# Second layer's attention: heads in two column tiles, v straight from x, arguments and scores one head ahead

### What is the reference?

```python
xz = x @ W_up                                  # x: the normed residual
x_mlstm, z = jnp.split(xz, 2, axis=-1)         # 288 + 288
xc = silu(causal_depthwise_conv(x_mlstm, conv_w) + conv_b)
q, k, v = xc @ Wq, xc @ Wk, x_mlstm @ Wv       # v comes from the half before the convolution
ig, fg = concat(q, k, v) @ (Wi, Wf) + (bi, bf)
D = jnp.exp(log_D - max_log_D)                 # causal decay per head
C = (q_h @ (k_h / sqrt(36)).T) * D
normalizer = jnp.maximum(abs(C.sum(-1)), jnp.exp(-max_log_D)) + 1e-6
h = (C / normalizer) @ v_h
h = (h - mean(h)) / sqrt(var(h) + 1e-5) * norm_w   # per head
out = ((h + skip * xc) * silu(z)) @ W_down
```

### Which lines change?

- `attend` takes two heads at once. The stationary operand is 64 columns per head (36 channels of v, their sum, a one for the sum of weights, zeros) and the two heads write rows 0 to 63 and 64 to 127 of the bank, with their matmuls alternating. It runs four times per batch in place of eight; ScalarE copies four banks of 128 rows in place of three of 111, and 8 transposes of 128 rows turn them back in place of 6 of 111.
- v is x times a product `W_up[:, :288] @ Wv`, made once at the stage's start and split into high and low parts, with a column of sums for each head. Per tile it is 2 x 3 fp32r matmuls of 296 columns, in place of 3 float32 ones of 288. x's high and low parts are kept until v is done. The weight `wup_turned` is a new load.
- The head norm takes the mean from the column of sums and centres the raw outputs; the normalizer enters through its square and a scale. VectorE copies v in 2 instructions in place of 6.
- TensorE issues arguments and scores of head h+1 ahead of the side tasks of head h.

```diff
@@ v, on TensorE
-                        at = CONV_K - 1 + t * P
+                        tok = slice(t * P, (t + 1) * P)
+                        for k in range(KD):
+                            last = matmul_split(pe, bank[:, 0:MH * VW], (x_high[:, k, tok], x_low[:, k, tok]),
+                                                (wv_high[:, k, :], wv_low[:, k, :]),
+                                                start=(k == 0), stop=(k == KD - 1))
+                    last.then_inc(v_done, 1)
+
+                def make_value_weights():
+
+                    for k in range(KD):
                         for i in range(KI):
-                            last = pe.matmul(bank[:, 0:INNER], xm[:, s, i, at:at + P], m.wv[:, i, :],
+                            last = pe.matmul((ps1, po)[k][0:C, 0:INNER], m.wup_turned[:, i, k * C:(k + 1) * C], m.wv[:, i, :],
                                              start=(i == 0), stop=(i == KI - 1))
-                    last.then_inc(v_done, 1)
+                    last.then_inc(wv_made, 1)
@@ attend, and TensorE's order of heads
-                def attend(b, s, hd):
-                    g = hd // MGH
-                    pe.wait_ge(weighted, MH * b + hd + 1)
-                    if hd % MGH == 0:
-                        over(pe, o_copied, MG * b + g)
-                    end = hd % MGH == MGH - 1 or hd == MH - 1
-                    va = v_diag[:, s, :, hd * MOUT:(hd + 1) * MOUT]
-                    pe.matmul(po[0:MOUT, 0:T], va[:, 0, :], ct[:, hd % 3, 0:T], start=(hd % MGH == 0), stop=False,
-                              skip_group_check=True)
-                    pe.matmul(po[0:MOUT, P:T], va[:, 1, :], ct[:, hd % 3, T:TRI], start=False, stop=end,
-                              skip_group_check=True).then_inc(summed, 1)
+                def attend(b, s, p):
+                    pe.wait_ge(weighted, MH * b + 2 * p + 2)
+                    over(pe, o_copied, PAIRS * b + p)
+                    for t, (at, first) in enumerate(((0, 0), (T, P))):
+                        for j in range(2):
+                            hd = 2 * p + j
+                            ins = pe.matmul(po[j * VCOL:(j + 1) * VCOL, first:T], v_cols[:, s, t, hd, :],
+                                            ct[:, hd % 4, at:at + T - first], start=(t == 0), stop=(t == TT - 1),
+                                            skip_group_check=True)
+                            if t == TT - 1:
+                                ins.then_inc(summed, 1)
...
+                    argue(b, s, 0)
+                    score(b, s, 0)
                     for hd in range(MH):
-                        argue(b, s, hd)
-                        score(b, s, hd)
-                        if hd >= 2:
-                            attend(b, s, hd - 2)
+                        if hd + 1 < MH:
+                            argue(b, s, hd + 1)
+                            score(b, s, hd + 1)
+                        if hd in (2, 4, 6):
+                            attend(b, s, hd // 2 - 1)
...
-                    attend(b, s, MH - 2)
-                    attend(b, s, MH - 1)
+                    attend(b, s, PAIRS - 1)
@@ turn_out
-                        for g in range(MG):
-                            last = pe.transpose(bank[:, g * MOUT:(g + 1) * MOUT], ot[:, s, g, t * P:(t + 1) * P],
-                                                m.ident[0:MOUT, 0:MOUT])
+                        for p in range(PAIRS):
+                            last = pe.transpose(bank[:, p * P:(p + 1) * P], ot[:, s, p, t * P:(t + 1) * P], m.ident[:, :])
@@ ScalarE
+                def copy_value_weights():
+                    act.wait_ge(wv_made, 1)
+                    for k, bank in enumerate((ps1, po)):
+                        last = act.activation(wv_all[:, k, :, 0:MD], bank[0:C, 0:INNER].rearrange("p (i w) -> p i w", w=MD),
+                                              ACT.Copy)
+                    last.then_inc(wv_copied, 1)
+                    act.wait_ge(wv_summed, 1)
+                    act.activation(wv_high[:, :, :], wv_all[:, :, :, :].rearrange("p k i w -> p k (i w)"),
+                                   ACT.Copy).then_inc(wv_raised, 1)
...
-                    over(act, up_done, 3 * b)
+                    over(act, v_done, b)
                     act.wait_ge(norm.turned, b + 1)
                     act.activation(x_high[:, :, :], pair(misc, C), ACT.Copy).then_inc(x_raised, 1)
@@ late, on VectorE, first batch
                     lower_weights(1, 3)
+                    dve.wait_ge(wv_copied, 1)
+                    for k in range(KD):
+                        last = dve.tensor_reduce(wv_all[:, k, :, MD], wv_all[:, k, :, 0:MD], AX_X, ALU.add)
+                    last.then_inc(wv_summed, 1)
+                    dve.wait_ge(wv_raised, 1)
+                    dve.tensor_tensor(wv_low[:, :, :], wv_all[:, :, :, :].rearrange("p k i w -> p k (i w)"), wv_high[:, :, :],
+                                      ALU.subtract).then_inc(wv_split, 1)
                     lower_xconv(b, s)
@@ VectorE, main
-                        over(dve, summed, n - 2)
-                        dve.tensor_tensor(ct[:, hd % 3, :], pscore[hd % 2][:, 0:TRI], decay[:, hd % 3, :],
+                        over(dve, summed, n - 2 - hd % 2)
+                        dve.tensor_tensor(ct[:, hd % 4, :], pscore[hd % 2][:, 0:TRI], decay[:, hd % 3, :],
                                           ALU.mult).then_inc(weighted, 1)
@@ head_stats and head_center on VectorE
+                    for t in range(TT):
+                        st.mark(dve.tensor_scalar(mean[:, t, :], raw[t][:, :, MD], -1.0 / MD, None, ALU.mult))
...
+                        dve.tensor_tensor(hc[:, t, :, :], raw[t][:, :, 0:MD], wide(mean[:, t, :], 2, MD), ALU.add)
...
+                    st.mark(dve.tensor_tensor(rden2[:, :], rden[:, :], rden[:, :], ALU.mult))
```

More of the change, by code:

```diff
@@ L40 @@
 GR = MGH * MD
-MOUT = GR + MGH
-MSTEP = MOUT + MD
+VW, VCOL = MD + 1, 64
+PAIRS = MH // 2
 CONV_K = 4
@@ L1067, in mlstm @@
         qm = sb("qm", [GR, 2, MH, T])
-        v_diag = sb("v_diag", [P, 2, TT, MH * MOUT + MOUT + 1])
+        v_cols = sb("v_cols", [P, 2, TT, MH, VCOL])
+        wv_high = sb("wv_high", [C, KD, MH * VW], F32R)
+        wv_low = sb("wv_low", [C, KD, MH * VW], F32R)
+        wv_all = sb("wv_all", [C, KD, MH, VW])
         gw = sb("gw", [C, 2, KI, GATE_W])
@@ L1083, in mlstm @@
         decay = sb("decay", [P, 3, TRI])
[L1084 to L1093, removed]
+        ct = sb("ct", [P, 4, TRI])
+        ot = sb("ot", [P, 2, PAIRS, T])
+        den = sb("den", [P, TT, MH])
+        mean = sb("mean", [P, TT, MH])
+        rden = sb("rden", [P, TT * MH])
+        rden2 = sb("rden2", [P, TT * MH])
+        hc = sb("hc", [P, TT, MH, MD])
+        hsq = sb("hsq", [P, TT, MH, MD])
+        hsum = sb("hsum", [P, TT * MH])
+        hvar = sb("hvar", [P, TT * MH])
+        hrstd = sb("hrstd", [P, TT * MH])
+        hscale = sb("hscale", [P, TT * MH])
         hln = sb("hln", [P, TT, INNER])
@@ L1139, in mlstm @@
         head_var = sem("ml_head_var")
-        head_rstd = sem("ml_head_rstd")
+        head_root = sem("ml_head_root")
+        head_scaled = sem("ml_head_scale_ready")
+        wv_made = sem("ml_value_weights_made")
+        wv_copied = sem("ml_value_weights_copied")
+        wv_summed = sem("ml_value_weights_summed")
+        wv_raised = sem("ml_value_weights_high_ready")
+        wv_split = sem("ml_value_weights_split")
         hln_ready = sem("ml_head_norm_ready")
@@ L1147, in mlstm @@
         CONV, GATE, HEAD, OUTS = KI * CONV_K, 10, 13, KI
+        SETUP = 8
         to_split = ((m.wup[:, :, :], wup_high[:, :, :], wup_low[:, :, :]),
@@ L1151, in mlstm @@
                     (m.wk[:, :, :], wqk_high[:, 1, :, :], wqk_low[:, 1, :, :]))
[L1153 to L1158, removed]
         with nc.Block() as block:
@@ L1167, in _ @@
                 norm.pool(pool, 0, 0)
-                pool.memset(v_diag[:, :, :, :], 0.0).then_inc(setup, 1)
-                pool.wait_ge(setup, 5)
                 for s in range(2):
-                    for t in range(TT):
-                        for g in range(MG):
-                            pool.memset(diag(v_diag[:, s, t, :], g, GR, 1), 1.0).then_inc(setup, 1)
+                    pool.memset(v_cols[:, s, :, :, VW + 1:VCOL], 0.0).then_inc(setup, 1)
+                    pool.memset(v_cols[:, s, :, :, VW:VW + 1], 1.0).then_inc(setup, 1)
                 m.wait_load(pool, 3)
@@ L1201, in back @@
                     pool.wait_ge(head_var, b + 1)
-                    pool.tensor_tensor(hrstd[:, :], hvar[:, :], m.neg_half[:, 0:TT * 9], ALU.pow).then_inc(head_rstd, 1)
+                    pool.tensor_tensor(hrstd[:, :], hvar[:, :], m.neg_half[:, 0:TT * MH], ALU.pow).then_inc(head_root, 1)
+                    pool.wait_ge(head_root, b + 1)
+                    pool.tensor_tensor(hscale[:, :], hrstd[:, :], rden[:, :], ALU.mult).then_inc(head_scaled, 1)
                 def main(b, s, nxt, ahead, prev):
```

(92 more changed lines are left out.)

### What does the profiler show before the change?

One profiled execution on the slowest core, in us unless ns is written; L12 is line 12 of the kernel. 1 busy time (PEld: TensorE's weight loads), 2 busy tenths in 40 slices (PEclk: granted clock), 3 DMA queues, 4 the chain that ended last, 5 costly groups with the idle time before them and its releaser, 6 DMA issues. The chain is left out here.

```text
span 1024.1 us, 19407 instructions
## 1 busy us (share of the span) xinstructions
PE 889.1 (87%) x6454; PEld 793.4 (77%) x6454; DVE 669.2 (65%) x1717; ACT 442.6 (43%) x903; POOL 222.2 (22%) x234
## 2 busy tenths in 40 slices
PE   3469887799999958899999999946999799999994
PEld 2346555799999956788889888735878699999994
DVE  2447665766666555477878787745666577887771
ACT  2346655433333325555664566412201245555551
POOL 4511110200000020213222312311000134444542
PEclk9668889799999978899999999985689899999998
DMA  3983550000000000000000000003400256666751
GB/s 97 281 194 98 111 125 15 2 1 1 2 0 0 1 0 1 2 1 1 2 1 1 0 0 1 2 0 80 135 17 24 93 179 203 201 215 225 227 168 15
DMA packets 28373, 69.67 MB, mean 68 GB/s; under 512 B 7962, under 2 KB 20026, under 8 KB 25914
## 3 DMA queue, kind: packets, MB, share of 16 engines
q1 hardware_dynamic: 21402, 60.77, 19.6%
q0 software_dynamic: 6912, 8.13, 4.0%
HBM read 57.75 MB, written 11.14 MB: 67 GB/s over the span
## 5 line engine op out<-in xcount | busy, mean ns | idle before, releaser
L637 DVE SCALAR_TENSOR_TENSOR ta_sq<-ta_sq,causal 128x512 f32<-128x512 f32 x96 | 66.6, 707 | 51.2 <-ACT ta_sq L546 49.5
L183 POOL TENSOR_TENSOR rstd<-vareps,neg_half 128x2 f32<-128x2 f32 x32 | 23.3, 728 | 322.3 <-DVE vareps L161 322.2
L546 ACT ACTIVATE ta_sq<-bank 128x512 f32<-128x512 f32 x96 | 56.3, 599 | 64.8 <-PE bank L440 64.5
L2017 POOL DMA_INDIRECT out<-ec_y,ec_ids x32 | 54.3, 1697 | 93.0 <-ACT ec_y L2269 88.1
L1000 DVE SCALAR_TENSOR_TENSOR h<-bank,re_comb,h 128x192 f32<-128x192 f32 (+1 forms) x128 | 47.5, 413 | 40.7 <-PE bank L823 39.2
L2169 PE MATMUL bank<-ec_wd,ec_act_e 128*128 128x192 f32 x384 | 70.2, 326 | 0.0
L440 PE MATMUL bank<-ta_qs,ta_ks 96*128 96x256 bf16 x192 | 40.2, 309 | 33.0 <-DMA ta_ks<-qk_parts 28.6
L2448 DVE TENSOR_TENSOR ec_wgu_low<-ec_wgu,ec_wgu_high 128x512 fp32r<-128x512 f32 x96 | 66.3, 694 | 2.8
L879 ACT ACTIVATE re_relu<-bank 128x512 f32<-128x512 f32 x56 | 33.4, 596 | 78.3 <-PE bank L785 78.1
L2156 PE MATMUL bank<-ec_xgt_high,ec_wgu_high 128*128 128x256 f32 x192 | 60.4, 315 | 2.4 <-DVE ec_xgt_high L2454 2.4
L2169 PEld LDWEIGHTS bank<-ec_wd,ec_act_e 128*128 128x128 f32 x384 | 61.8, 190 | 0.0
(11 more groups left out here) (273 smaller groups left out, 2741.5 us busy)
## 6 DMA issues: line engine op xcount, KB each, us to landing
ec_wgu<-in_wgu SPq DMA_DIRECT2D x16, 1536.0 KB, 7.7
ec_wd<-in_wd SPq DMA_DIRECT2D x16, 576.0 KB, 3.7
qk_parts<-ta_parts SPq DMA_DIRECT2D x8, 576.0 KB, 3.0
ta_ks<-qk_parts SPq DMA_DIRECT2D x48, 96.0 KB, 4.5
ta_qs<-qk_parts SPq DMA_DIRECT2D x8, 288.0 KB, 3.8
w<-in_w SPq DMA_DIRECT2D x1, 1792.0 KB, 7.7
w<-in_w SPq DMA_DIRECT2D x1, 1728.0 KB, 11.7
ta_qs<-qk_parts SPq DMA_DIRECT2D x8, 192.0 KB, 4.2
```

Of the source, the lines that this page charges most:

```text
L546: act.activation(sq[:, (AJ * s + hd) % NSQ, :, :], pscore[hd % 2][:, :].rearrange("p (t n) -> p t n", t=TT), ACT.Square, bias=1.0, scale=0 ...
L637: dve.scalar_tensor_tensor(out=one, in0=one, scalar=1.0, in1=m.causal[:, :, :], op0=ALU.add, op1=ALU.mult).then_inc(weighted, 1)
L2017: pool.indirect_dma_start(out[:, :], bass.IndirectOffsetOnAxis(ap=ids[:, s, t:t + 1], axis=0), y[:, s, t, :], None, compute_op=ALU.add).th ...
```

### How long did it take before?

| what | value |
|---|---|
| time, median of 3 runs | 1022.31 us (1021.03 to 1025.35) |
| profiled execution | 1025.92 us, span 1024.1 us |
| PE busy | 889.1 us (87%) |
| PE weight loads busy | 793.4 us (77%) |
| DVE busy | 669.2 us (65%) |
| ACT busy | 442.6 us (43%) |
| mean granted TensorE clock | 0.914 |

### Did it help?

Change in run time: +3.8%.

| | before | after |
|---|---|---|
| median | 1022.1 us | 1062.57 us (1059.99 to 1063.33) |
| ratio | | 1.0383, 95% interval 1.036 to 1.0407 |
| profiled span | 1024.1 us | 1061.2 us |

The change makes the kernel 40 us slower. The forecast was 1011 us, with 1020 as its upper bound.

The account below looks back on a forecast made before the run. TensorE was taken to bound full batches, busy 31.60 of 32 us, until VectorE's products take over. Terms -11 - 7 + 1.6 + 3 + 4 made about -10, a little more from the shorter head norm: 1011 us, range 1001 to 1020.

Parts of the forecast that it names:

- bind TensorE one product closer to VectorE: Arguments and scores issued one head ahead: at most 0.4 us of idle gained, 0.5 us a batch lost, 3 us in all.
- way to the other side: Column tiles do not overlap and TensorE waits for VectorE's products: 1026 us; chance of slower 0.06.
- v -11: New fp32r v on TensorE: 1.5 us in place of 2.91 us a batch, 11 us off over eight.
- changes of tile shape +6.4: Switching TensorE to another tile shape: eight changes cost about 0.8 us a batch.
- transposes +1.6: Two more transposes on TensorE give back about 0.2 us a batch, 1.6 us in all.
- waits +12: In the slower case, TensorE waits about 1.5 us more per batch for VectorE's products.
- chain at the start +4: First batch: a chain between TensorE, ScalarE and VectorE, to end before the convolution is activated, costs about 4 us.
- Work taken from TensorE there should come off the span: In full batches TensorE sets the time, so saved work shortens the span until VectorE's chain of products takes over.
- v and the tiles alone: Savings on TensorE: 11 us from v and 7 us from the column tiles, shape changes included.
- partial overlap: Two column tiles on TensorE overlap in part: about 1.7 us off a batch, not 2.6, before shape changes.

### Why was the prediction wrong?

**The main cause is TensorE's new order of heads.** With the old order put back and the column tiles, v from x and the new head norm kept, the kernel took 1016.8 us in place of 1062.6 us; with the new order alone in the kernel before it took 1091.3 us. Scores of head h+1 need the bank that VectorE frees with product h-1 (its product of decay and scores for head h-1). Put ahead of TensorE's side tasks, they hold those tasks back until VectorE has come that far, and VectorE itself waits for the side tasks. The gate projection started 2.35 us ahead of product 2 before and 1.5 us behind its start after; from product 2 to product 4 VectorE took 11.3 us in place of 7.6 us (all by the traces). The other changes along the batch nearly cancel: 1.1 us more from product 5 to 7, 1.3 us less from product 1 to 2. The distance of two batches (from one product to the same one of the next batch) went from 34.3 us to 38.0 and 38.8 us where the clock held.

**The prediction named this cost and sized it some fifteen times too small.** It said that arguments and scores ahead "bind TensorE one product closer to VectorE" and counted 0.5 us a batch, 3 us in all, in a sum that came to 1011 us. The measured price of the order, beside the rest of the change, is 46 us. The step that failed is that a wait was costed as a short pause of TensorE. Between VectorE's products 1 and 2 lie a head norm on VectorE and 4.9 us of ScalarE's side tasks, two of them table loads of 1.28 us (582.28 to 587.19 us after, as long as before), and what stands behind such a wait in TensorE's queue is late for everyone. The forecast's way to the other side, 1026 us, had the same fault: it let TensorE wait 1.5 us more in each batch, and the batches moved apart by 4 us. Its sum is wrong besides. By its own terms (v -11, changes of tile shape +6.4, transposes +1.6, waits +12, chain at the start +4) it gives +13 and not +4, still far from +40.

**The clock was left out.** Before, the granted clock was 1.00 in every full batch. After, it fell to half speed (1.2 GHz) six times for 3 to 7 us, each time at or within some 2 us behind a wait of TensorE: five times one of 1.65 to 2.54 us, once two of 1.15 and 0.77 us. With matmuls of no use put into the waits at heads 3 and 6 the kernel took 1047.0 us, 15.5 us less, and four of the six falls were gone. By the traces 12.3 us of that lie in this stage, and the rest in the last one, where the two kernels do the same work. So of the 40 us at least 12 are clock, and the rest is the longer chain, about 4 us in each of 7 distances, less the 6 us that the rest of the change gains.

**"Work taken from TensorE there should come off the span" was wrong too, and this was the first step of the sum.** TensorE was busy 31.6 of 32 us, and that was read as the limit. But a second chain of nearly the same length was hidden below it; by the traces it goes through ScalarE and VectorE and back to TensorE's side tasks. Once TensorE's work became some 3 us shorter per batch, the batches with the old order stayed 34.1 to 35.2 us apart. TensorE computing v twice, 1.6 us more in each batch, moved the time from 1016.8 to 1020.3 us, and not by the 12 us that a TensorE limit would give. So even without the harmful order the change came out as -6 us, where the sum had -18 us for v and the tiles alone, and by the traces what this stage gained was gained in its first and last batches and not in the full ones. Leaving out one tap of the convolution (1.2 us a batch on VectorE) gained nothing (1021.8 us, in part behind falls of the clock): VectorE only waited longer for ScalarE's exponential of head 2, 2.6 us. Which piece of it would have to be shortened first was not tried, nor which of the two limits held in the kernel before.

**The terms of TensorE's work were near.** v was put at 1.5 us in place of 2.91 us; the trace after gives 610.12 - 608.37 = 1.75 us:

```profile
608.37 0.43 PE L121 MATMUL bank<-ml_wv_high,ml_x_high 96*128 96x296 f32 x1
...
610.12 0.28 PE L1379 MATMUL bank<-ml_parts,pick_head 96*128 96x256 bf16 x1
```

The tiles were put at partial overlap, 0.87 us for two heads. They overlap fully: a pair takes 612.01 - 611.21 = 0.80 us, changes of tile shape included, where two heads took 1.30 us:

```profile
610.90 0.38 PE L1393 MATMUL bank<-ml_qm,ml_kT 108*128 108x128 f32 x2
611.21 0.87 PE L1402 MATMUL bank<-ml_ct,ml_v_cols 128*64 128x256 f32 x8
612.01 0.64 PE L192 MATMUL bank<-ident,xn 128*96 128x128 f32 x4
```

**The chain at the stage's start cost nothing.** It was put at 4 us. The first argument of the stage starts at 422.3 us in both traces.

### What carries over to other kernels?

Work issued ahead in an in-order queue is only free if it does not itself wait: look at what the early instruction waits for, and at who waits for what stands behind it. An engine that is busy 99% of the time shows that it is a limit, not that it is the only one; follow one batch round through all engines and compare the length of that chain with the busy time, before counting saved work in full. Watch the granted clock behind waits of TensorE, and fill them once as a test: here that took 15 us off a loss of 40.

### What did the runs show of the hardware?

- Two column tiles of 64 columns run side by side in float32 too, though each product is two instructions on the same tile and only every second pair of neighbours is on different tiles. With the old order, eight such instructions, which one after the other would need 1.30 us by the rows of the kernel before, took 562.18 - 561.48 = 0.70 us:

```profile
561.48 0.87 PE L1402 MATMUL bank<-ml_ct,ml_v_cols 128*64 128x256 f32 x8
562.18 1.46 PE L1256 MATMUL bank<-ml_xconv,ml_gw 96*40 96x256 f32 x6
```

The Trainium skill, "TensorEngine Tiling (Array Packing)", section "Key Properties", states that different tiles can execute weight loads and matmuls in parallel. The trace agrees, with 0.70 us against 1.30 us. The same section states that a change of tiling mode drains the engine. No run here shows the drain as such. The step into the 64-column tiles took 611.21 - 610.90 = 0.31 us, where the same scores are followed by the sum of 111 columns after 0.22 us in the kernel before, so about 0.1 us. On the way out the eight instructions took 0.70 us up to a product of 40 columns (old order, above) and 0.80 us up to transposes of 96 columns (the kernel after), which again is 0.1 us.

- A wait of TensorE can cost more than its length. Five waits of 1.65 to 2.54 us each had 3 to 7 us of matmuls at a granted clock of 0.50 at their end or within some 2 us behind it, that is 1.2 GHz: for 256 columns of fp32r 0.21 us from start to start in place of 0.12 us. Others as long had none: one of 2.53 us that ended at 520.1 us. One fall stood behind two waits of only 1.15 and 0.77 us. Useless matmuls in the place of waits made the kernel 15.5 us faster, 12.3 of them in this stage.
